# The lead of an adaptive-bias mixture-of-experts kernel: first pair tile by tile, weights issued from ACT's queue

### What is the reference?

```python
# x: (64, 64, 256) f32; cat: (64,) ids below 32; W: (32, 256, 256); b: (32, 256)
h = einsum('bti,bio->bto', x, W[cat]) + b[cat][:, None, :]
logits = einsum('btd,ed->bte', h, gate_w)            # 8 experts
top_val, top_idx = top_k(logits, 2)
top_w = softmax(top_val, axis=-1)
y_all = einsum('btd,edm->btem', h, We)               # We: (8, 256, 256)
out = x + sum(take_along_axis(y_all, top_idx[..., None], axis=2) * top_w[..., None], axis=2)
```

### What does the change do?

The first group is taken as two steps of one tile each (steps 0 and 1), and each later group is one step, so that the semaphores count steps. SyncE's queue issues x tiles 0 and 1, three of the four W matrices of group 0, x tiles 2 and 3, and goes on with group 1. ScalarE's queue issues the fourth W matrix and the experts' weights: bank 0 before ScalarE's first copy, banks 1 to 4 after the copy of the bias. VectorE, not GpSimd, makes the first tile's h_low. TensorE turns x tile 1 ahead of the first cond, turns the first tile back ahead of the second cond, and turns x of group 1 within tile 0's experts.

```diff
+        def whole(g):
+
+            return g + G
+
+        def tiles_of(step):
+
+            return (0, slice(step, step + 1)) if step < G else (step - G + 1, slice(0, G))
+
...
             def load_x(u):
                 sp.dma_start(x_sb[:, u % XRING, :], x_t[u]).then_inc(x_in[u % XRING], 16)
 
-            def load_w(g):
+            def load_w(g, t, b):
+                at = (g * G + t) * BT + b
+                c = sp.value_load(cats[0:1, at:at + 1], min_val=0, max_val=C - 1)
+                sp.dma_start(w_sb[:, g % WRING, t, b], W[bass.ds(c, 1)].rearrange("a (k p) o -> p (a k) o", p=P)
+                             ).then_inc(w_in[g % WRING][t], 16)
+
+            def load_group(g):
                 for t in range(G):
                     for b in range(BT):
-                        at = (g * G + t) * BT + b
-                        c = sp.value_load(cats[0:1, at:at + 1], min_val=0, max_val=C - 1)
-                        sp.dma_start(w_sb[:, g % WRING, t, b], W[bass.ds(c, 1)].rearrange("a (k p) o -> p (a k) o", p=P)
-                                     ).then_inc(w_in[g % WRING][t], 16)
-
-            def load_we(n):
-                for e in EXPERTS[n]:
-                    sp.dma_start(we_f[:, :, e * D:(e + 1) * D], We[e].rearrange("(k p) m -> p k m", p=P)
-                                 ).then_inc(we_in[n], 16)
+                        load_w(g, t, b)
 
             sp.dma_start(cats[:], cat.rearrange("(a b) -> a b", a=1)).then_inc(cats_in, 16)
             load_x(0)
+            load_x(1)
             sp.wait_ge(cats_in, 16)
-            load_w(0)
-            load_we(0)
-            load_we(1)
+            load_w(0, 0, 0)
+            for b in range(BT):
+                load_w(0, 1, b)
             load_x(2)
-            load_we(2)
             load_x(3)
-            load_we(3)
-            load_we(4)
-            load_w(1)
+            load_group(1)
             for u in range(2 * G, 4 * G):
                 load_x(u)
-            load_w(2)
+            load_group(2)
             for u in range(4 * G, XRING):
                 load_x(u)
...
-                    sp.wait_ge(conded, u // G + 1)
-                    load_w(u // G + WRING)
+                    sp.wait_ge(conded, whole(u // G))
+                    load_group(u // G + WRING)
...
-            def h_low(g):
+            def h_low(step):
+                g, t = tiles_of(step)
                 j = g % 2
-                pool.wait_ge(hhi_ok, g + 1)
+                pool.wait_ge(hhi_ok, step + 1)
                 if g >= 2:
 
                     pool.wait_ge(banked, (g - 1) * G * (BANKS - 1))
-                nc.gpsimd.tensor_tensor(h_lo[:, j], h_f[:], h_hi[:, j].bitcast(F32),
+                nc.gpsimd.tensor_tensor(h_lo[:, j, t], h_f[:, t], h_hi[:, j, t].bitcast(F32),
                                         ALU.subtract).then_inc(hlo_ok, 1)
 
-            for g in range(GROUPS):
-                h_low(g)
+            for step in range(1, GROUPS + G - 1):
+                h_low(step)
 
...
+            def load_we(n):
+                for e in EXPERTS[n]:
+                    act.dma_start(we_f[:, :, e * D:(e + 1) * D], We[e].rearrange("(k p) m -> p k m", p=P)
+                                  ).then_inc(we_in[n], 16)
+
             act.dma_start(cats_all[:], cat.partition_broadcast(C)).then_inc(small_in, 16)
             act.dma_start(bias_sb[:], bias).then_inc(small_in, 16)
             act.dma_start(gate_sb[:], gate).then_inc(small_in, 16)
-            act.dma_start(x_sb[:, 1, :], x_t[1]).then_inc(x_in[1], 16)
-
-            def x_copy(g):
-                act.wait_ge(turned, g + 1)
-                if g >= 1:
-                    act.wait_ge(conded, g)
-                nc.scalar.activation(x_turn[:], ps_turn[:], ACT.Copy).then_inc(xturn_ok, 1)
-
-            def h_copy(g):
-                act.wait_ge(conded, g + 1)
-                if g >= 1:
-                    act.wait_ge(backed, g)
-                nc.scalar.activation(h_tok[:], ps_cond[:], ACT.Copy).then_inc(htok_ok, 1)
-
-            def h_high(g):
+            act.wait_ge(cats_in, 16)
+            c = act.value_load(cats[0:1, 1:2], min_val=0, max_val=C - 1)
+            act.dma_start(w_sb[:, 0, 0, 1], W[bass.ds(c, 1)].rearrange("a (k p) o -> p (a k) o", p=P)
+                          ).then_inc(w_in[0][0], 16)
+            load_we(0)
+
+            def x_copy(step):
+                g, t = tiles_of(step)
+                act.wait_ge(turned, step + 1)
+                if step >= G:
+                    act.wait_ge(conded, whole(g - 1))
+                nc.scalar.activation(x_turn[:, t], ps_turn[:, t], ACT.Copy).then_inc(xturn_ok, 1)
+
+            def h_copy(step):
+                g, t = tiles_of(step)
+                act.wait_ge(conded, step + 1)
+                if step >= G:
+                    act.wait_ge(backed, whole(g - 1))
+                nc.scalar.activation(h_tok[:, t], ps_cond[:, t], ACT.Copy).then_inc(htok_ok, 1)
+
+            def h_high(step):
+                g, t = tiles_of(step)
                 j = g % 2
-                act.wait_ge(hf_ok, g + 1)
+                act.wait_ge(hf_ok, step + 1)
                 if g >= 2:
                     act.wait_ge(banked, (g - 1) * G * (BANKS - 1))
-                    act.wait_ge(hlo_ok, g - 1)
-                nc.scalar.activation(h_hi[:, j], h_f[:], ACT.Copy).then_inc(hhi_ok, 1)
+                    act.wait_ge(hlo_ok, whole(g - 2))
+                nc.scalar.activation(h_hi[:, j, t], h_f[:, t], ACT.Copy).then_inc(hhi_ok, 1)
 
...
-            h_copy(0)
+            for n in range(1, BANKS):
+                load_we(n)
             x_copy(1)
             we_high(0)
+            h_copy(0)
             h_high(0)
+            h_copy(1)
             we_high(1)
+            h_high(1)
             we_high(2)
             exp_second(0)
             we_high(3)
             we_high(4)
-            h_copy(1)
-            x_copy(2)
+            x_copy(whole(1) - 1)
+            h_copy(whole(1) - 1)
+            x_copy(whole(2) - 1)
             exp_second(1)
-            h_high(1)
-            h_copy(2)
-            x_copy(3)
+            h_high(whole(1) - 1)
+            h_copy(whole(2) - 1)
+            x_copy(whole(3) - 1)
             exp_second(2)
             for g in range(1, GROUPS):
                 if g + 1 < GROUPS:
-                    h_high(g + 1)
+                    h_high(whole(g + 1) - 1)
                 if g + 2 < GROUPS:
-                    h_copy(g + 2)
+                    h_copy(whole(g + 2) - 1)
                 if g + 3 < GROUPS:
-                    x_copy(g + 3)
+                    x_copy(whole(g + 3) - 1)
...
-            def cond_sum(g):
-                dve.wait_ge(backed, g + 1)
-                if g >= 1:
-                    dve.wait_ge(hlo_ok, g)
-                else:
+            def cond_sum(step):
+                g, t = tiles_of(step)
+                dve.wait_ge(backed, step + 1)
+                if step >= G:
+                    dve.wait_ge(hlo_ok, whole(g - 1))
+                elif step == 0:
                     dve.wait_ge(pre_copied, 2)
-                nc.vector.tensor_tensor(h_f[:].rearrange("p g k (b t) -> p (g k b) t", b=BT),
-                                        ps_back[:].rearrange("p g k (b t) -> p (g k b) t", b=BT),
-                                        bias_t[:, g * G:(g + 1) * G].rearrange("p g k b -> p (g k b)")
-                                        .unsqueeze(2).to_broadcast([P, G * K * BT, T]),
+                n = t.stop - t.start
+                nc.vector.tensor_tensor(h_f[:, t].rearrange("p g k (b t) -> p (g k b) t", b=BT),
+                                        ps_back[:, t].rearrange("p g k (b t) -> p (g k b) t", b=BT),
+                                        bias_t[:, g * G + t.start:g * G + t.stop].rearrange("p g k b -> p (g k b)")
+                                        .unsqueeze(2).to_broadcast([P, n * K * BT, T]),
                                         ALU.add).then_inc(hf_ok, 1)
+
+            def first_low():
+                dve.wait_ge(hhi_ok, 1)
+                nc.vector.tensor_tensor(h_lo[:, 0, 0:1], h_f[:, 0:1], h_hi[:, 0, 0:1].bitcast(F32),
+                                        ALU.subtract).then_inc(hlo_ok, 1)
 
...
+            we_low(0)
             cond_sum(0)
-            for n in range(3):
-                we_low(n)
+            first_low()
+            we_low(1)
+            cond_sum(1)
+            we_low(2)
...
-            def turn(g):
-                if g >= 1:
-                    pe.wait_ge(xturn_ok, g)
...
-                    pe.wait_ge(hlo_ok, u // G + 1)
+                    pe.wait_ge(hlo_ok, whole(u // G) if u // G else u + 1)
...
+            turn(1)
             cond(0)
-            turn(1)
+            back(0)
+            cond(1)
             pe.wait_ge(pre_copied, 2)
-            back(0)
             experts(0, 0)
+            back(1)
             for u in range(TILES):
                 experts(u, 1)
```

(54 more changed lines are left out.)

### Where does the old version spend its time?

One profiled execution on the slowest core, in us unless ns is written; L12 is line 12 of the kernel. 1 busy time (PEld: TensorE's weight loads), 2 busy tenths in 40 slices (PEclk: granted clock), 3 DMA queues, 4 the chain that ended last, 5 costly groups with the idle time before them and its releaser, 6 DMA issues.

```text
span 249.8 us, 4367 instructions
## 1 busy us (share of the span) xinstructions
PE 234.5 (94%) x1350; PEld 189.0 (76%) x1350; DVE 173.9 (70%) x600; ACT 41.3 (17%) x89; POOL 21.6 (9%) x24
## 2 busy tenths in 40 slices
PE   4638999999999999999999999999999999999994
PEld 2226777888878787887878787887878788888883
DVE  0029565685868688585868679595868768599885
ACT  3143123002020301102020300202030200201000
POOL 1010002002020200102020200202020100202000
PEclk9999999999999999999999999999999999999999
DMA  4997721516134251514334152525233050000001
GB/s 124 290 359 230 232 78 43 168 45 188 63 107 149 65 171 52 182 42 139 116 117 138 56 157 64 161 72 145 90 90 120 30 163 21 24 21 21 22 30 35
DMA packets 28936, 27.59 MB, mean 110 GB/s; under 512 B 2250, under 2 KB 28914, under 8 KB 28914
## 3 DMA queue, kind: packets, MB, share of 16 engines
q1 hardware_dynamic: 28658, 27.14, 35.0%
q10 hardware_dynamic: 256, 0.18, 0.2%
HBM read 23.12 MB, written 4.19 MB: 109 GB/s over the span
## 4 chain that ended last, share of the span: by engine, by line
PE 86%; DVE 5%; SPq 3%; DMA 2%; ACT 1%; issue 1%; POOL 1%; DVEq 0%
PE ps_exp L466 69%; PE ps_cond L436 11%; PE ps_turn L424 3%; PE ps_back L447 3%; DVE acc L361 2%; DMA x_sb<-x_dram 2%; DVE we_lo L368 2%; SPq L151 1%; SPq L145 1%; SPq L146 1%; DVE h_f L299 1%; POOL h_lo L201 1%; ACT h_hi L232 1%; DMA cats<-cat_dram 0%; ACT we_hi L245 0%
## 5 line engine op out<-in xcount | busy, mean ns | idle before, releaser
L361 DVE SCALAR_TENSOR_TENSOR acc<-ps_exp,wt,acc 128x256 f32<-128x256 f32 x224 | 107.4, 479 | 44.7 <-PE ps_exp L466 41.0
L466 PE MATMUL ps_exp<-we_hi,h_hi 128*128 128x512 f32 (+2 forms) x320 | 114.6, 358 | 4.4 <-POOL h_lo L201 3.1
L466 PE MATMUL ps_exp<-we_lo,h_hi 128*128 128x512 f32 (+2 forms) x320 | 112.8, 353 | 0.0
L466 PE MATMUL ps_exp<-we_hi,h_lo 128*128 128x512 f32 (+2 forms) x320 | 112.4, 351 | 0.0
L466 PEld LDWEIGHTS ps_exp<-we_hi,h_hi 128*128 128x128 f32 x320 | 60.8, 190 | 14.5 <-POOL h_lo L201 3.9
L466 PEld LDWEIGHTS ps_exp<-we_hi,h_lo 128*128 128x128 f32 x320 | 60.9, 190 | 8.7
L466 PEld LDWEIGHTS ps_exp<-we_lo,h_hi 128*128 128x128 f32 x320 | 60.8, 190 | 8.4
L201 POOL TENSOR_TENSOR h_lo<-h_f,h_hi 128x512 fp32r<-128x512 f32 x16 | 20.7, 1291 | 206.0 <-ACT h_hi L232 206.0
L436 PE MATMUL ps_cond<-w_sb,x_turn 128*64 128x256 f32 x256 | 33.2, 402 | 1.1 <-DMA w_sb<-W_dram 1.1
L239 ACT ACTIVATE ex<-top 128x1 f32<-128x1 f32 x32 | 9.4, 295 | 143.3 <-DVE top L309 143.3
L436 PEld LDWEIGHTS ps_cond<-w_sb,x_turn 128*64 128x64 f32 x256 | 17.5, 141 | 11.8 <-issue 4.1
(11 more groups left out here) (29 smaller groups left out, 60.5 us busy)
## 6 DMA issues: line engine op xcount, KB each, us to landing
w_sb<-W_dram SPq DMA_DIRECT2D x64, 256.0 KB, 2.8
out_dram<-acc SPq DMA_DIRECT2D x32, 128.0 KB, 1.7
x_sb<-x_dram SPq DMA_DIRECT2D x31, 128.0 KB, 2.2
we_f<-We_dram SPq DMA_DIRECT2D x8, 256.0 KB, 4.5
x_sb<-x_dram ACTq DMA_DIRECT2D x1, 128.0 KB, 2.1
bias_sb<-bias_dram ACTq DMA_DIRECT2D x1, 32.0 KB
cats_all<-cat_dram ACTq DMA_DIRECT2D x1, 8.0 KB
cats<-cat_dram SPq DMA_DIRECT2D x1, 0.2 KB
```

What stands on the lines that cost most here:

```text
L361: nc.vector.scalar_tensor_tensor(out=acc[:, j, e % 2, :], in0=ps_exp[bank][:, at:at + D], scalar=wt[:, j, e:e + 1], in1=before, op0=ALU.mu ...
L466: last = nc.tensor.matmul(ps_exp[bank][:, 0:width], h[:, j, t, k, :], w[:, k, cols], start=(n == 1), stop=(n == 3 * K))
```

### What were the times without the change?

| what | before |
|---|---|
| time, median of 3 runs | 251.93 us (251.52 to 252.34) |
| the profiled execution: its own time, its span | 251.6 us, 249.8 us |
| busy of the span: PE, VectorE, ScalarE, GpSimd | 234.5, 173.9, 41.3, 21.6 us |
| PE busy in 0 to 5, 5 to 10, 10 to 15, 15 to 20, 20 to 25, 25 to 30 us | 1.32, 3.92, 2.35, 2.21, 4.15, 4.50 us |
| DMA in 5 to 10, 10 to 15, 15 to 20 us | 245, 351, 346 GB/s |
| first expert matmul starts | 18.95 us |
| mean of a pair's x_copy, h_copy, cond_sum, h_high, h_low | 591, 582, 684, 632, 1291 ns |
| share of the chain that ended last: PE, DVE | 86%, 5% |

### What did the forecast say?

The prediction took the lead's chain through ACT and VectorE as the bound: without the x wait but with seven issues, bank 2's we_lo ends at 19.6 us and bank 3 starts about 1.5 us earlier, giving 250.4 us, range 249.2 to 251.8.

### What happened to the run time?

Faster: a run takes 0.61% less time than it did.

| what | before | after |
|---|---|---|
| time, median of 20 runs | 251.76 us (250.43 to 252.51) | 250.02 us (249.34 to 251.48) |
| ratio after to before, 95% interval | | 0.9939 [0.9922, 0.9955] |
| the profiled execution: its own time, its span | 251.6, 249.8 us | 249.36, 247.5 us |
| first expert matmul starts | 18.95 us | 13.44 us |
| we_lo of bank 2 ends | 21.12 us | 19.15 us |

Faster by 0.6%, some 1.5 us by the ratio.

What follows compares the result with a forecast made beforehand.

Steps and rivals of the forecast that it cites:

- The change can act only on the lead: Expert matmuls keep TensorE full from about 25 us; a chain through ACT and VectorE sets the lead's end.
- the wait for x tile 3: In the lead, the first pair waits 4.69 us for it behind the weights in one queue; the change removes this.
- Seven weight issues on ACT come ahead of its copies: On ACT after bias_t ends near 6.6 us: seven issues at 0.49 us, ending at 10.0 us.
- The sum of the chain: ACT and VectorE steps from bias_t near 6.6 us to bank 2's we_lo at 19.6; bank 3 about 1.5 us earlier.
- The time of 250.4 us: Whole kernel: predicted 250.4 us, range 249.2 to 251.8; chance of faster 0.72, same 0.16, slower 0.12.
- The steps behind we_lo of bank 2 are the same as before: Between bank 2's we_lo and bank 3: steps unchanged, so bank 3's start shifts about 1.5 us, lasting to the end.
- The first expert matmul comes some 5 us earlier: TensorE in the lead: starts experts some 5 us earlier, but loses most of this waiting for the splits.
- The other side: Shared DMA engines: 6 MB in near 20.4 us; if bank 2's weights came then, 253.5 us; chance of slower 0.12.
- The change as one chain: The lead: issue order and tile steps summed together in one chain, bank 3 starting about 1.5 us earlier.

### Why the prediction held, and which of its terms was off

The forecast was 250.4 us, 1.5 us less than before; 250.02 us were measured, 1.5 us less by the ratio.

The main cause of the measured gain is that the first pair of tiles no longer waits for x tiles 2 and 3 of the next group, issued in one queue among the experts' weights. Before, cond of the pair (its multiplication by W) ended at 11.31 us, but TensorE (PE) then had to turn x tiles 2 and 3 first, and stood 1.74 and 0.91 us for them before it could turn the pair back:

```profile
13.05 0.66 PE L424 MATMUL ps_turn<-ident,x_sb 128*128 128x128 f32 x2 [1.74 <-DMA x_sb<-x_dram]
14.62 0.69 PE L424 MATMUL ps_turn<-ident,x_sb 128*128 128x128 f32 x2 [0.91 <-DMA x_sb<-x_dram]
15.10 1.06 PE L447 MATMUL ps_back<-ident,h_tok 128*128 128x128 f32 x4
```

Behind TensorE this held the splits of the experts' weights on ACT (ScalarE, which makes the high parts, we_hi) and DVE (VectorE, the low parts, we_lo). With the change, bank 3 of the first tile's expert matmuls starts at 23.54 us instead of 25.50, 1.96 us earlier, and the rest of the kernel shifts with it. Moving nothing but x tiles 2 and 3 ahead of the weights in the old kernel moved bank 3 to 23.23 and the time from 251.59 to 248.53 us (249.27 in the traced execution).

That bank 3's start is what counts shows over all six profiled executions: the time less that start is nearly the same. Two of the kernels are halves of the change: the old kernel with only the new issue order of the loads (x tiles early on SyncE, experts' weights from ACT's queue), and the changed kernel, its first pair in steps of one tile, with the loads issued as before.

| kernel | bank 3 starts | its own time | difference |
|---|---|---|---|
| before | 25.50 us | 251.6 us | 226.1 us |
| the whole change | 23.54 | 249.36 | 225.8 |
| old kernel, new issue order alone | 21.59 | 247.41 | 225.8 |
| old kernel, x tiles 2 and 3 ahead of the weights | 23.23 | 249.27 | 226.0 |
| whole change, weights of banks 1 to 4 issued by SyncE | 21.69 | 247.63 | 225.9 |
| tile steps alone, loads as before | 23.99 | 251.54 | 227.6, of which 1.5 at a lower clock |

Point by point:

- *The change can act only on the lead (the first 25 us), through the chain of ACT and VectorE.* Held, as the table shows. The 4.69 us that the forecast gave for the wait for x tile 3 is its load's time from issue to landing; TensorE itself stood 1.74 and 0.91 us.
- *Seven weight issues on ACT come ahead of its copies, each 0.49 us.* Held in the main: ACT copied nothing for 3.38 us. Six of the issues took 3.31 us, 0.55 each; the first, 0.38 us, ran beside the copy of the bias. What they cost was not split off in the forecast: with the weights of banks 1 to 4 issued by SyncE instead, bank 3 starts 1.85 us earlier (21.69) and the kernel takes 247.69 us.
- *The sum of the chain: we_lo of bank 2 ends at 19.6 us, bank 3 starts 1.5 us earlier.* This is the term that was mis-sized: 19.15 and 1.96 us. About 0.3 us arose at the head, where ACT's copy of the bias was taken to end at 6.6 us, as before, and ended at 6.31. Before, that copy had waited 0.33 us for TensorE, whose small matmuls of the bias ended at 6.28. Now x tile 1 is turned behind them and they ended at 5.53, so that ACT's own copies led, the first of them, of one tile, in 0.38 us instead of 0.60. The issues ended at 9.65, not 10.0, the copies behind them at 10.87, not 11.3, and the steps from there to we_lo of bank 2 came 0.25 to 0.45 us early.
- *The time of 250.4 us.* That the 1.5 us of the forecast and of the ratio agree is in part luck: the start of bank 3 moved by 1.96 us, and a lower granted clock, 0.993 in the mean of four of the 20 executions, took some 0.3 us of that back.
- *The steps behind we_lo of bank 2 are the same as before.* Held: from its end to the start of bank 3's we_lo it took 3.11 us before and 3.12 after.
- *The first expert matmul comes some 5 us earlier, but most of that is lost.* Held: 5.5 us earlier, and TensorE then stood 4.2 us in three waits for we_lo. With the new issue order alone the first expert matmul comes 1.6 us later than with the whole change, and the kernel, at 247.42 us, is 2.6 us faster.
- *The other side: the experts' weights, sharing the DMA engines with W of groups 1 and 2, come too late (253.5 us).* It did not happen. They took up to 8.7 us from issue to landing instead of 5.2, but no split waited for them: the chain through the copies was slower still. DMA moved 362 and 374 GB/s from 10 to 15 and 15 to 20 us, against 351 and 346 before. By the Trainium skill (DMA: Bandwidth & Descriptors, Issuing engines are not separate DMA queues), DMAs from different engines run on the same 16 DMA engines, and a second issuing engine saves only issue time, usually small beside the transfer. The first half agrees with these rates. For the second, one issue was small here too, 0.55 us against 3.6 to 8.7 us to landing, but the 3.31 us of six in a row stood on an engine whose copies were on the chain.
- *The change as one chain.* The forecast did not split it, and its two halves do not add. The issue order alone starts bank 3 3.91 us earlier, the tile steps alone 1.51, both together 1.96. Either half takes the x wait off. Together, tile 1's copy of x queues behind ACT's issues, and the copies of tile 1 come between the splits of banks 1 and 2. With the pair in one step, ACT has nothing to copy between the bias, which ends at 6.52 us, and 10.88 us, when cond is done, so its issues, done at 9.98, delay nothing, and the two splits run back to back.

### What carries over to other kernels?

Find the one event from which the kernel runs at its steady pace, and judge each reordering of the lead by that event's start, not by the first matmul's. Before moving loads to another queue, look at what the issuing engine does next: here the issues were free where the engine would have waited anyway, and delayed bank 3 by 1.85 us where they stood, 3.31 us long, in front of a copy on the chain. When a change has two parts that take away the same wait, try each alone; here the order of the loads alone beat both together by 2.6 us.

### What was not expected of the hardware?

TensorE's granted clock in the lead differs from run to run of one kernel. In the traced execution of the changed kernel with its loads issued as before, TensorE was busy 0.01 us of 22 to 24 us; then the granted clock fell from 1.00 to 0.50 (1.2 of 2.4 GHz), and the 18 matmuls from bank 3 on took 1.53 us longer (rows: stretch, us, busy of PE, matmuls, clock, DMA share, GB/s):

```profile
22.00:24.00 2.00, 0.01 (x1) 1.00 0.75 219
24.00:26.00 2.00, 2.00 (x7) 0.72 0.86 248
26.00:28.00 2.00, 2.00 (x11) 0.50 0.79 268
```

The three other runs of that kernel took 250.21 to 250.50 us at a mean clock of 0.998 or more. The idle stretch alone does not settle it: in the traced execution of the whole change TensorE stood idle for the same 2.23 us before bank 3, and the granted clock stayed at 1.00 from 22 to 26 us. The four runs of the changed kernel at 0.993 would fit such a fall, but none of them was traced.

A lower mean clock did not mean a slower run. With the old kernel and the new issue order alone TensorE stood idle for 2.79 us up to 15.04 us, and the clock was at half from 15 to 20 us (mean of the execution 0.986). Yet this kernel had the lowest median of all, 247.42 us:

```profile
10.00:15.00 5.00, 2.08 (x14) 0.90 1.06 368
15.00:20.00 5.00, 4.96 (x15) 0.50 1.09 376
20.00:25.00 5.00, 4.85 (x27) 0.92 1.01 323
```

The half-rate stretch fell on banks 0 to 2 of tile 0, where TensorE is ahead of the splits: it still waited 0.15 us before bank 3. Its transposes of x at 10.76 us, ahead of that stretch, were quick instead: four took 0.69 us, where in the kernel before two took as long (0.66 and 0.69). The clock column did not show this: it reads 1.00 from the start in the kernel before too, where 512-column matmuls began 0.42 us apart as late as 21 us, and 0.24 us apart from 22.1 us on.
